# Opening of a macaron layer on eight cores: weights loaded as f32 and cast on chip, the first tile turned on TensorE

**Profile.** The page is one execution under the profiler, slowest core; times in us unless marked ns, Lnnn a source line. Parts: engine busy times, 40 slices in busy tenths (PEclk is TensorE's granted clock), DMA queues, the critical chain, the costliest instruction groups (busy, mean ns, idle before and its releaser), DMA issues.

```text
span 1468.1 us, 22446 instructions; the slowest of 8 cores (1457.0 to 1468.1 us)
## 1 busy us (share of the span) xinstructions
PE 1400.5 (95%) x6448; PEld 627.9 (43%) x6448; DVE 1157.0 (79%) x2016; ACT 816.0 (56%) x1144; POOL 373.0 (25%) x446
## 2 busy tenths in 40 slices
PE   6965999999999999999999799999999999999996
PEld 2422444444444444444444344444444444444442
DVE  0555888888888888888746588888888888888888
ACT  0242444454544444444564676767677767676772
POOL 5101122222221122212000233322333333223333
PEclk9987999999999999999999999999999999999999
DMA  9797777998866676664361425445534455465324
GB/s 131 194 233 140 194 188 183 193 203 210 186 173 194 194 190 157 177 168 134 80 229 48 126 72 158 152 158 172 169 124 124 152 157 151 159 171 172 122 88 144
DMA packets 234713, 233.78 MB, mean 159 GB/s; under 512 B 200288, under 2 KB 204384, under 8 KB 226528
## 3 DMA queue, kind: packets, MB, share of 16 engines
q1 hardware_dynamic: 28032, 168.88, 32.4%
q10 hardware_dynamic: 196416, 48.78, 20.5%
q0 software_dynamic: 10144, 14.68, 7.1%
HBM read 114.34 MB, written 83.89 MB: 135 GB/s over the span
## 4 chain that ended last, share of the span: by engine, by line
PE 88%; DMA 3%; DVE 2%; ACT 2%; issue 2%; POOL 1%; ACTq 1%; DVEq 0%; POOLq 0%
PE pp L344 42%; PE pp L512 15%; PE pp L367 14%; PE pp L488 14%; DMA uf<-u 2%; PE pp L327 2%; PE pp L315 1%; DMA W<-A 1%; ACTq L612 1%; POOL W L227 1%; DVE xr L956 0%; ACT rr L623 0%; DVE tr L949 0%; DVE er L862 0%; ACT er L665 0%
## 5 line engine op out<-in xcount | busy, mean ns | idle before, releaser
L344 PE MATMUL pp<-u2f,W 128*128 128x512 bf16 x3008 | 669.3, 380 | 19.7 <-DMA u2f<-u 19.7
L344 PEld LDWEIGHTS pp<-u2f,W 128*128 128x128 bf16 x3008 | 294.7, 98 | 376.2 <-issue 22.6
L512 PE MATMUL pp<-Mb,uf 128*128 128x512 bf16 x1024 | 231.7, 382 | 17.1 <-DMA uf<-u 14.6
L367 PE MATMUL pp<-Mb,uf 128*128 128x512 bf16 x1024 | 232.8, 381 | 11.8 <-DMA uf<-u 11.8
L488 PE MATMUL pp<-W 128*128 128x512 bf16 x960 | 209.7, 379 | 0.0
L512 PEld LDWEIGHTS pp<-Mb,uf 128*128 128x128 bf16 x1024 | 98.4, 98 | 147.2 <-issue 35.9
L367 PEld LDWEIGHTS pp<-Mb,uf 128*128 128x128 bf16 x1024 | 100.4, 98 | 133.2 <-issue 14.5
L287 POOL TENSOR_SCALAR rs<-mv 128x1 f32<-128x1 f32 x64 | 28.5, 446 | 469.4 <-DVE mv L811 467.1
L684 ACT ACTIVATE tr<-tr 128x1024 f32<-128x1024 f32 x64 | 67.7, 1058 | 141.0 <-DVE tr L949 132.3
L249 POOL TENSOR_TENSOR rs<-rs,c_mhalf 128x1 f32<-128x1 f32 x64 | 66.2, 1034 | 313.4 <-DVE rs L825 313.4
L622 ACT ACTIVATE er<-pp,bk_s 128x512 f32<-128x512 f32 x128 | 86.8, 678 | 100.1 <-PE pp L344 59.5
(11 more groups left out here) (63 smaller groups left out, 1521.3 us busy)
## 6 DMA issues: line engine op xcount, KB each, us to landing
xr<-x SPq DMA_DIRECT2D x16, 2048.0 KB, 12.3
y1sp<-xr SPq DMA_DIRECT2D x16, 2048.0 KB, 7.1
xr<-y1sp SPq DMA_DIRECT2D x16, 2048.0 KB, 9.9
out<-xr SPq DMA_DIRECT2D x63, 512.0 KB, 2.8
u2sp<-u2f SPq DMA_DIRECT2D x16, 1024.0 KB, 4.6
u2f<-u2sp SPq DMA_DIRECT2D x15, 1024.0 KB, 11.9
W<-A POOLq DMA_DIRECT2D x16, 128.0 KB, 11.0
W<-Wt POOLq DMA_DIRECT2D x16, 128.0 KB, 13.5
```

The lines of the kernel that those rows point to most:

```text
L344: ins = t.matmul(out=bank, lhsT=w[:, D * d + 128 * c: D * d + 128 * c + 128], rhs=fm[:, TILE * d: TILE * d + TILE], start=(d == 0), stop=( ...
L367: ins = t.matmul(out=F1PAIR(b)[:, 512 * h: 512 * h + 512], lhsT=UF[b % 4][:, 128 * c: 128 * c + 128], rhs=Mb[:, D * c + 512 * h: D * c + 5 ...
L512: ins = t.matmul(out=fpair(k, q)[:, 512 * h: 512 * h + 512], lhsT=UF[b % 4][:, 128 * c: 128 * c + 128], rhs=Mb[:, D * c + 512 * h: D * c + ...
```

**Old kernel.**

- time, median of 3 runs: 1476.41 us (1473.49 to 1476.72)
- the profiled execution: 1469.62 us; span of its slowest core 1468.1 us (cores 1457.0 to 1468.1)
- TensorE matmul busy: 1400.5 us, 95% of the span
- VectorE, ScalarE, GpSimd busy: 79%, 56%, 25%
- mean granted TensorE clock of the cores: 0.984 to 0.990 of full speed
- chain that ended last: PE 88%, DMA 3%, VectorE 2%, ScalarE 2%

**Reference program.**

```python
x = x + 0.5 * tanh(layernorm(x) @ weight @ aux_weight1 @ aux_weight2 + bias)       # FFN, first time
u = layernorm(x)
Q, K = elu(u @ Wq + bq) + 1, elu(u @ Wk + bk) + 1
V    = u @ Wv + bv
KV, Ksum = sum over the sequence of K * V, of K
x = x + gelu((Q * KV / (Q * Ksum + 1e-6)) @ Wo + bo)
x = x + 0.5 * tanh(layernorm(x) @ weight @ aux_weight1 @ aux_weight2 + bias)       # FFN, same weights
```

**Patch.** A1, Wt and A2 are loaded as f32 into the rooms of the x tiles and of Tr, A1 and A2 from SyncE's queue and Wt from ScalarE's; ScalarE and VectorE cast them to bf16. P is computed over all eight row blocks per chunk of A1, first with the left half of Wt, then with the right. Seven blocks, not six, of u1 are turned on TensorE, and so are the four blocks of u2's first tile, whose normalization moves from ScalarE to GpSimd. Wk and Wv no longer wait for x(1). ffn1(6) moves ahead of the first K chunk. The orders of all engines in the opening, and for the first iterations of the loop, are new (`due` and the `lead_` functions).

```diff
-NPE = 6
+NPE = 7
+    A1F = [XR[c // 4][:, D * (c % 4): D * (c % 4) + D] for c in range(NCH)]
+    WT0F = [XR[2][:, 512 * c: 512 * c + 512] for c in range(NCH)]
+    WT1F = Tr
+    A2F = [XR[2 - c // 4][:, D * (c % 4): D * (c % 4) + D] for c in range(NCH)]
...
+    def due(lead, j):
+        return range(lead(j - 1) + 1, min(lead(j) + 1, NB))
+    def lead_n1(j):
+        return j + 7 if j < 7 else j + 8
+    def lead_s1(j):
+        return j + 8 if j < 6 else j + 9
...
     # SyncE
         for c in range(NCH):
-            s.wait_ge(s_w1[2][c], 16)
+            s.dma_start(out=A1F[c], in_=a1_d[128 * c: 128 * c + 128, :]).then_inc(s_a1[c], 16)
+        for c in range(NCH):
+            if c < 4:
+                s.wait_ge(v_cast, 4 * c + 3)
+            else:
+                s.wait_ge(a_cast, c + 1)
+                s.wait_ge(v_cast, 2 * c + 2)
+            s.dma_start(out=A2F[c], in_=a2_d[128 * c: 128 * c + 128, :]).then_inc(s_a2[c], 16)
...
         load_x(0)
...
-        for c in range(NCH):
-            s.wait_ge(s_a2[c], 16)
+        s.wait_ge(a_cast, NCH + 4)
+        s.wait_ge(v_cast, 2 * NCH + 8)
         load_x(1)
     # GpSimd
-        for c in range(NCH):
-            load_chunk(W2, a1_d, c, s_w1[0][c], 0, 512)
-            load_chunk(W1, wt_d, c, s_w1[0][c], 0, 512)
...
         g.wait_ge(p_pt, 16)
-        g.wait_ge(s_x[1], 16)
         load(W1, wk_d, s_wk)
         load(W2, wv_d, s_wv)
+        def norm2_first(b):
...
+            g.tensor_scalar(out=U[2 + b % 2], in0=XR[0][:, D * b: D * b + D], scalar1=rs[2][b][:, 2:3],
+                            scalar2=rs[2][b][:, 1:2], op0=ALU.add, op1=ALU.mult).then_inc(g_n2, 1)
     # TensorE
+        def u2_transpose(q):
+            t.wait_ge(g_n2, q + 1)
...
+            for c in range(NCH):
+                ins = t.transpose(out=psT[(NPE + q) % 2][:, 128 * c: 128 * c + 128],
+                                  in_=U[2 + q % 2][:, 128 * c: 128 * c + 128], identity=ibf)
+            ins.then_inc(p_t2, 1)
...
+        u1_transpose(6)
+        ffn1(4)
+        u2_transpose(0)
+        u2_transpose(1)
+        ffn1(5)
+        u2_transpose(2)
+        ffn1(6, between=3)
     # ScalarE
+        for c in range(NCH):
+            a.dma_start(out=WT0F[c], in_=wt_d[128 * c: 128 * c + 128, 0:512]).then_inc(s_wt0[c], 16)
+        for i in range(4):
+            a.dma_start(out=WT1F[i].rearrange("p (c d) -> p c d", d=512), ...
+        for c in range(NCH):
+            a.wait_ge(s_a1[c], 16)
+            a.activation(out=W2[:, D * c: D * c + 512], in_=A1F[c][:, 0:512], func=AF.Copy).then_inc(a_cast, 1)
...
+        k_out(0, 0)
         u1_turn(7)
+        k_out(0, 1)
     # VectorE
+        for c in range(NCH):
+            v.wait_ge(s_wt0[c], 16)
+            v.tensor_copy(out=W1[:, D * c: D * c + 512], in_=WT0F[c]).then_inc(v_cast, 1)
+            v.wait_ge(s_a1[c], 16)
+            v.tensor_copy(out=W2[:, D * c + 512: D * c + D], in_=A1F[c][:, 512:D]).then_inc(v_cast, 1)
...
+        bias1(4)
+        norm1(7)
+        stats1(8)
+        bias1(5)
+        bias1(6)
```

More of the change, by code:

```diff
@@ L77, in build_program @@
     psT = [HB[6 + i].bitcast(BF16) for i in range(2)]
+    A1F = [XR[c // 4][:, D * (c % 4): D * (c % 4) + D] for c in range(NCH)]
+    WT0F = [XR[2][:, 512 * c: 512 * c + 512] for c in range(NCH)]
+    WT1F = Tr
+    A2F = [XR[2 - c // 4][:, D * (c % 4): D * (c % 4) + D] for c in range(NCH)]
     sem = nc.alloc_semaphore
     s_ibf, s_bcol, s_bf, s_bo = sem("s_ibf"), sem("s_bcol"), sem("s_bf"), sem("s_bo")
-    s_w1 = [[sem(f"s_w1_{h}_{c}") for c in range(NCH)] for h in range(3)]
+    s_a1 = [sem(f"s_a1_{c}") for c in range(NCH)]
+    s_wt0 = [sem(f"s_wt0_{c}") for c in range(NCH)]
+    s_wt1 = [sem(f"s_wt1_{i}") for i in range(4)]
     s_a2 = [sem(f"s_a2_{c}") for c in range(NCH)]
@@ L100, in build_program @@
     a_nb = sem("a_nb")
+    a_cast, v_cast = sem("a_cast"), sem("v_cast")
+    p_t2, a_t2, g_n2 = sem("p_t2"), sem("a_t2"), sem("g_n2")
     a_pt, a_m, a_t1, a_th1, a_n2, a_kr = (sem(n) for n in ("a_pt", "a_m", "a_t1", "a_th1", "a_n2", "a_kr"))
@@ L142, in kbank, with lead_s2, lead_n2 @@
     def kbank(c):
-        return PP[1 + c % 2][:, 0:512]
+        return PP[2 - c % 2][:, 0:512]
     def vbank(c):
-        return PP[1 + c % 2][:, 512:1024]
+        return PP[2 - c % 2][:, 512:1024]
+    ACT_A2, DVE_A2 = (0, 2, 4, 6), (1, 3, 5, 7)
+    def due(lead, j):
[4 more added lines that the diff above has]
+        return j + 8 if j < 6 else j + 9
+    def lead_s2(j):
+        return j + 5 if j < 1 else j + 6
+    def lead_n2(j):
+        return j + 4 if j < 2 else j + 5
     def sync_program(s):
-        s.dma_start(out=ibf, in_=ibf_d).then_inc(s_ibf, 16)
-        for n in ("bq", "bk", "bv"):
-            s.dma_start(out=bcol[n], in_=bcol_d[n]).then_inc(s_bcol, 16)
         def load_x(k):
@@ L158, in sync_program @@
         for c in range(NCH):
-            s.wait_ge(s_w1[2][c], 16)
+            s.dma_start(out=A1F[c], in_=a1_d[128 * c: 128 * c + 128, :]).then_inc(s_a1[c], 16)
[6 more added lines that the diff above has]
+            s.dma_start(out=A2F[c], in_=a2_d[128 * c: 128 * c + 128, :]).then_inc(s_a2[c], 16)
+        s.dma_start(out=ibf, in_=ibf_d).then_inc(s_ibf, 16)
+        for n in ("bq", "bk", "bv"):
+            s.dma_start(out=bcol[n], in_=bcol_d[n]).then_inc(s_bcol, 16)
         load_x(0)
         s.dma_start(out=BF, in_=brow_d["bfn"].partition_broadcast(128)).then_inc(s_bf, 16)
-        for c in range(NCH):
-            s.wait_ge(s_a2[c], 16)
+        s.wait_ge(a_cast, NCH + 4)
+        s.wait_ge(v_cast, 2 * NCH + 8)
         load_x(1)
@@ L174, in sync_program @@
                     s.dma_start(out=Q0F[i], in_=u2sp[0][:, 2 * D * i: 2 * D * i + 2 * D]).then_inc(s_q0f, 16)
-            for q in range(4):
-                s.wait_ge(s_u2t[q], 16 * (k + 1))
+            if k == 0:
+                s.wait_ge(a_t2, 4)
+            else:
+                for q in range(4):
+                    s.wait_ge(s_u2t[q], 16 * k)
             s.dma_start(out=u2sp[k], in_=U2F[k % 2]).then_inc(s_u2st[k % 2], 16)
@@ L179, in sync_program @@
                 s.wait_ge(s_y1st[k % 3], 16 * (k // 3 + 1))
-                s.wait_ge(a_n2, 4 * (k + 1))
+                if k == 0:
+                    s.wait_ge(g_n2, 4)
+                else:
+                    s.wait_ge(a_n2, 4 * k)
                 load_x(k + 3)
@@ L192, in sync_program @@
             s.wait_ge(s_u2st[i], 16 * (NT // 2))
-        s.wait_ge(a_n2, NB)
+        s.wait_ge(a_n2, NB - 4)
         load_y1(0)
@@ L231, in load @@
                         in_=src.rearrange("(c p) d -> p c d", p=128)).then_inc(done, 16)
-        for c in range(NCH):
-            load_chunk(W2, a1_d, c, s_w1[0][c], 0, 512)
-            load_chunk(W1, wt_d, c, s_w1[0][c], 0, 512)
[L236 to L241, removed]
         g.wait_ge(v_const, 1)
+        g.wait_ge(p_pt, 16)
+        load(W1, wk_d, s_wk)
+        load(W2, wv_d, s_wv)
         def rstd_ln1(b):
@@ L253, in rstd_ln2 @@
             g.wait_ge(v_s2, b + 1)
-            if b >= 4:
-                g.wait_ge(a_n2, b - 3)
+            if 4 <= b < 8:
+                g.wait_ge(g_n2, b - 3)
+            elif b >= 8:
+                g.wait_ge(a_n2, b - 7)
             g.tensor_tensor(out=r[:, 1:2], in0=r[:, 0:1], in1=c_mhalf, op=ALU.pow).then_inc(g_r2, 1)
-        for b in range(4):
-            rstd_ln1(b)
-        g.wait_ge(p_pt, 16)
-        g.wait_ge(s_x[1], 16)
-        load(W1, wk_d, s_wk)
-        load(W2, wv_d, s_wv)
+        def norm2_first(b):
+            if b < 2:
+                g.wait_ge(p_t1, b + 3)
+            else:
+                g.wait_ge(p_t2, b - 1)
+            g.wait_ge(g_r2, b + 1)
+            g.tensor_scalar(out=U[2 + b % 2], in0=XR[0][:, D * b: D * b + D], scalar1=rs[2][b][:, 2:3],
+                            scalar2=rs[2][b][:, 1:2], op0=ALU.add, op1=ALU.mult).then_inc(g_n2, 1)
+        rstd_ln1(0)
+        rstd_ln1(1)
+        rstd_ln1(2)
+        rstd_ln1(3)
         rstd_ln1(4)
         rstd_ln1(5)
-        for b in range(4):
-            rstd_ln2(b)
         rstd_ln1(6)
+        rstd_ln1(7)
+        rstd_ln2(0)
+        norm2_first(0)
+        rstd_ln2(1)
+        norm2_first(1)
+        rstd_ln2(2)
+        norm2_first(2)
+        rstd_ln2(3)
+        norm2_first(3)
+        rstd_ln1(8)
         rstd_ln2(4)
-        rstd_ln1(7)
         rstd_ln2(5)
[L272 to L278, removed]
+        for j in range(1, NB):
+            for b in due(lead_s1, j):
+                rstd_ln1(b)
+            for b in due(lead_s2, j):
+                rstd_ln2(b)
             if 8 <= j < 8 + NCH:
@@ L295, in norm3 @@
                             scalar2=r[:, 1:2], op0=ALU.add, op1=ALU.mult).then_inc(g_n3, 1)
-        g.wait_ge(a_n2, NB)
+        g.wait_ge(a_n2, NB - 4)
         for q in range(4):
             g.wait_ge(s_u1t[q], turned1(NB - 4 + q))
-            g.wait_ge(s_u2t[q], 16 * (NB // 4))
+            g.wait_ge(s_u2t[q], 16 * (NB // 4 - 1))
```

(217 more changed lines are left out.)

**Estimate beforehand.** TensorE was taken to bound the kernel, with the change acting on its first 140 us. The terms -35 + 2.3 + 2.5 + 5 + 1 gave about -24 us, with contention -22: 1454 us, range 1444 to 1464.

**After the run.** New time over old: 0.9953, so close to no change.

The changed kernel took 1466.88 us, the kernel before in the same comparison 1474.85 us (medians of nine runs each); the ratio is 0.9953 with a 95% interval of 0.9938 to 0.9969, about 7 us faster. Executions in which the cores of one die showed a lower granted clock than the others are left out of the ratios; the rest lie between 1462.0 and 1467.2 us after, 1468.6 and 1478.4 us before.

The account below looks back on a forecast made before the run.

Parts of the forecast that it names:

- the first tile's turns: Opening: TensorE's waits on DMA transposes, 19.7 us for the normalized first tile and 11.8 us for block 6, would go.
- The extra blocks turned on TensorE: Opening: five more blocks turned on TensorE were to add 2.3 us.
- the lag behind VectorE: Opening: the last turned blocks, tied to VectorE's statistics and residuals, were put 2 to 3 us behind TensorE.
- I allow 5 us of waiting there: Block 7, still turned by DMA, would meet the load of a tile (13.1 us a tile); 5 us allowed.
- the 35 us taken as lost before: Kernel before, P's end (44.85 us) to ffn1 of block 6's end (138.1 us): 93 us, 58 of them work.
- P at 46 us: Front: P = A1ᵀ·Wt was to end at 37 to 49 us, taken as 46, against 45 before.
- The way to a slower kernel: Opening: if plain loads share bandwidth badly, VectorE holds at tile 2's statistics, giving about 1480 us; chance of slower 0.05.
- The 24 MB of that reckoning: Opening loads, at the stretch's mean of 172 GB/s, were to land only at 140 us in the slower case.
- 2 us for contention: End of the sum: a little more for contention took the forecast gain from about -24 to -22 us.

**Why the prediction was wrong.**

The forecast was 22 us faster, 1454 us with a range of 1444 to 1464; the kernel became 7 us faster, 1466.9 us. The main cause: the change did open the kernel about 20 us faster, and then gave back 13 us at three DMA turns of u1 that landed late, because a 2 MB tile load had been issued 2.2 to 2.8 us before them and the new lead left no room. Holding those loads until the turns had landed, with nothing else altered, took 14.6 us off the changed kernel (1451.9 us).

- **Right: the first tile's turns.** The prediction counted the waits on the first tile's DMA turn and on block 6's as gone. TensorE's wait for the first tile's DMA turn was 18 to 22 us on all cores before, and there was none after. The extra blocks turned on TensorE came at about the price given, 0.45 us each, and the lag behind VectorE, put at 2 to 3 us, was 1.5 + 0.6 us on the slowest core.
- **Wrong, the largest miss: "I allow 5 us of waiting there".** The prediction saw that block 7 would meet a tile's load, allowed 5 us for it, and stopped at that one collision; those of blocks 10 and 14 stood at nothing. On the mean of the cores block 7 waited 2.8 us, block 10 4.7 us and block 14 1.6 us. The lead of normalization and turn is seven blocks through iteration 6, not eight, so every turn up to block 14 is issued one iteration before its use, and two more loads fall in that time. Without its wait, block 7 would have begun 20.3 us earlier than before (139.6 - (122.1 - 2.8)); at block 15 the lead was 7.0 us. The difference, 13.3 us, is 9.1 us of idle time per core and some 4 us by which the blocks after it ran longer. Three runs bear this out: holding the loads won 14.6 us, an earlier lead alone won 8.7 us, and in the kernel before the short lead alone, kept throughout, cost 38 us, with one wait for each of the twelve later loads on the slowest core. Both halves could be seen beforehand: `lead_n1` in the diff said which turns had only one iteration, and the trace of the kernel before has a turn that took 11.5 us behind a load and was hidden by the longer lead.
- **Wrong: the 35 us taken as lost before.** They were read from the slowest core, which ended ffn1 of block 6 at 138.1 us. The mean of the eight cores is 132.7 us: the wait on block 6 was 11.8 us there and 1.7 to 7.0 us on the seven others. The change could not save that core's extra 5.4 us for the kernel's time, for some core is the slowest in every execution, and not always the same one: it stood 5.0 to 11.2 us above the mean of the eight before the change and 5.1 to 9.6 us after it.
- **Wrong, small in the end: P at 46 us.** The prediction let A1 and Wt arrive in 21 to 34 us, added 14 us for P's second half, and took 46 us out of 37 to 49 (its terms add up to 35 to 48). P came at 50.5 us on the mean. The rate assumed, 250 to 390 GB/s, was about right; the amount was not. The 8.4 MB of A1 and Wt did not arrive alone: from the windows of 10 us, some 13.7 MB had been moved by 47 us (1.9 + 3.1 + 3.2 + 3.2 + 0.7 x 3.3), which is A2 as well and part of tile 0. The last piece of Wt landed at 46.8 us. That was one limit; the other, which the prediction lacks, is that TensorE began P only at 18.9 to 20.7 us, behind the first casts, and then took some 31 us for it, in which it waited for Wt for 1.2 us at most, so P would have ended little earlier with Wt in time. Yet going back to the casting loads, with P done at 46.3 us, made the kernel 6.3 us slower: VectorE then waited 17.8 us for tiles 0 and 1, against 7.4 us for tile 1 alone. That run also put P's matmuls back in their old order, and the two were not separated. P's end was the wrong mark for that part of the change.
- **The way to a slower kernel did not come.** VectorE was to hold at the statistics of tile 2, whose load was to land only at 140 us. It didn't: on the slowest core the load landed at 101 us, VectorE took up these statistics at 108 us, and the trace shows no wait there. (The 24 MB of that reckoning leave out tile 2 itself and are counted in units of 1024 x 1024; with it they are 27.3 MB.)

The sum, from the forecast to the measurement: -22 us, + 5.4 us for the core that was read, + 8.3 us for the turns (13.3 instead of 5), + 1.3 us for the opening (K and V of the first chunk done at 112.2 us on the mean, against the 110.9 us that the forecast comes to with its 2 us for contention) gives -7 us.

**What to carry to other kernels.**

When an opening is made shorter by cutting how far one engine runs ahead, look up what each transfer with the smaller lead will meet on the DMA queues, one by one, until the old lead is back. A small transfer issued behind a large one should be priced at the rest of the large one. The order in which the two are issued can be worth more than the rest of a change: waits on SyncE ahead of three loads won twice what the whole change had won.
When a loss is read from one core of eight, read it from the others too before it goes into a sum.

**What the runs showed of the hardware.**

In these traces a turn of one block, 3.0 to 3.7 us without a load beside it, took 9.1 to 11.3 us when it was issued 2.2 to 2.8 us behind a 2 MB load, about the rest of the load, though the two are issued from different engines. The DMA view of the changed kernel, 110 to 130 us, has the packets (first by size; then queue, kind: packets, MB, share of 16 engines):

```profile
DMA packets 3841, 3.94 MB, mean 197 GB/s; under 512 B 3200, under 2 KB 3200, under 8 KB 3712
q1 hardware_dynamic: 672, 3.15, 54.4%
q10 hardware_dynamic: 3168, 0.79, 23.1%
```

The three turns on ScalarE's queue (q10) are 1056 packets each, of some 250 bytes. The 512 packets between 2 and 8 KB fit the 2 MB load on SyncE's queue (q1), at 4 KB each; the rest of q1 is a 1 MB store. The turn of block 10, issued at 151.4 us, and the load of tile 4 show how the two queues shared the engines, here in the microseconds from 155, 158 and 160 us:

```profile
q1 hardware_dynamic: 98, 0.40, 100.0%
q10 hardware_dynamic: 3, 0.00, 0.3%
...
q1 hardware_dynamic: 86, 0.35, 92.2%
q10 hardware_dynamic: 87, 0.02, 13.2%
...
q10 hardware_dynamic: 1147, 0.29, 127.7%
```

ScalarE's queue moved nothing for 3.6 us after the issue (the turn of block 9, issued at 140.4 us with no load beside it, began within 1.6 us), then went up to one packet for one of the load, and moved the bulk of its packets when the load was through. The Trainium skill's page "DMA: Bandwidth & Descriptors", section "Queues, rings and completion order", says that a DMA engine goes round its queues packet by packet. By that rule a turn with twice the load's packets would be done only after the load; the trace agrees in that, and in the one for one from 157 us on (78 and 75, then 86 and 87), but not in the first 3.6 us, whose cause stays open. No run here changed the size of the packets.

Issuing many loads held an engine here. ScalarE's timeline in the changed kernel:

```profile
1.07 4.99 ACTq L641 DMA_DIRECT2D xr<-Wt  x8
6.09 12.33 ACTq L643 DMA_DIRECT2D tr<-Wt  x4
18.51 1.28 ACT L648 ACT_TABLE_LOAD   x1 [18.51 <-issue]
19.81 3.23 ACT L648 ACTIVATE W<-xr 128x512 bf16<-128x512 f32 x6
```

Eight issues took 5 us, the next four 12.3 us, and ScalarE's first cast, for which TensorE waited, came at 19.8 us. VectorE had begun to cast its part of the first chunk at 7.5 us.

After the waits on turns in the kernel after, a lower clock was granted for a while on the slowest core, here after the first (windows: us, PE, PEld, DVE, ACT and POOL busy, PEclk, DMA share, GB/s):

```profile
120.00:130.00 10.00, 6.81 (x25) 2.57 (x24) 4.35 (x14) 2.80 (x4) 0.55 (x1) 0.83 0.69 173
130.00:140.00 10.00, 10.00 (x48) 4.53 (x47) 9.04 (x21) 3.48 (x5) 2.30 (x3) 1.00 0.64 237
```

0.83 is a mean of the two levels, 1.2 and 2.4 GHz. A wait of 3.2 us so cost another 1.7 us, by 5.30 us for a block against 3.62. Not every wait did: on another core a wait of 2.73 us was followed by a block of 3.61 us.
